# Where the transfers that stack the last layer's keys stand in the DMA queue of the third mixture

### What does this kernel compute?

```python
# third mixture (L = 2): 8 experts, 256 -> 1024 -> 256, each token goes to 2 of them
xs = xf[tok]
h = jax.nn.gelu(jax.lax.ragged_dot(xs, w1, tokens_per_expert), approximate=False)
ys = jax.lax.ragged_dot(h, w2, tokens_per_expert)
ys = ys * flat_w[order][:, None]
out = jnp.zeros_like(xf).at[tok].add(ys)
...
# fourth attention (L = 3): 16 heads of 16
q = split_heads(query @ Wq.T + bq)
k = split_heads(key @ Wk.T + bk)
v = split_heads(value @ Wv.T + bv)
scores = jnp.einsum('bhqd,bhkd->bhqk', q, k) / np.sqrt(HEAD_DIM)
weights = jax.nn.softmax(scores, axis=-1)
out = jnp.einsum('bhqk,bhkd->bhqd', weights, v)
```

### What does the change do?

In the loop of SyncE's program over the mixtures, the wait for the split keys and the 16 stacking transfers now stand ahead of the loop over e for L = 2. For L = 0 and L = 1 they stay behind the load of e = 3.

```diff
     for L in range(LAYERS - 1):
+        if L == 2:
+            sp.wait_ge(M.k_parts.sem, M.k_parts.at("3"))
+            stack_keys()
         for e in range(E):
 
             wait_used(sp, M, L, e)
             load_expert(*divmod(L * E + e + SLOTS, E))
-            if e == 3:
+            if L < 2 and e == 3:
 
                 sp.wait_ge(M.k_parts.sem, M.k_parts.at(str(L + 1)))
                 stack_keys()
```

### Where does the old version spend its time?

One profiled execution on the slowest core, in us unless ns is written; L12 is line 12 of the kernel. 1 busy time (PEld: TensorE's weight loads), 2 busy tenths in 40 slices (PEclk: granted clock), 3 DMA queues, 4 the chain that ended last, 5 costly groups with the idle time before them and its releaser, 6 DMA issues.

```text
span 554.9 us, 10489 instructions; the slowest of 8 cores (547.5 to 554.9 us)
## 1 busy us (share of the span) xinstructions
PE 490.2 (88%) x4092; PEld 394.6 (71%) x4092; DVE 300.9 (54%) x753; ACT 234.2 (42%) x611; POOL 62.9 (11%) x49
## 2 busy tenths in 40 slices
PE   2999999889999998897999968999797699997695
PEld 2988778578999986776899957776353258775552
DVE  3658867263334357784632376872864256764622
ACT  3541554322212228685222225765354243865221
POOL 0400000050000019232300000001600000000000
PEclk9999999987999999799789997999898899999699
DMA  7620200890649990000025999800069999705171
GB/s 210 200 96 1 96 2 13 291 288 13 216 146 178 125 308 2 1 2 2 1 82 193 138 124 366 317 4 1 1 210 333 165 170 360 270 3 178 50 266 54
DMA packets 18159, 75.94 MB, mean 137 GB/s; under 512 B 4148, under 2 KB 11653, under 8 KB 13248
## 3 DMA queue, kind: packets, MB, share of 16 engines
q1 hardware_dynamic: 18112, 75.28, 50.1%
HBM read 66.20 MB, written 0.20 MB: 120 GB/s over the span
## 4 chain that ended last, share of the span: by engine, by line
PE 74%; DVE 9%; ACT 7%; DMA 5%; issue 4%; SPq 0%; DVEq 0%; ACTq 0%
PE ring L659 36%; PE ring L674 10%; PE wide L916 8%; PE wide L786 6%; DMA expert_slots<-in_experts 4%; PE wide L812 3%; PE wide L805 2%; PE wide L997 2%; ACT weights L1246 2%; PE ring L1128 1%; PE wide L899 1%; DVE queries_or_hidden L1588 1%; DMA first_matrices<-in_wk 1%; PE ring L736 1%; DVE negmax L1580 1%
## 5 line engine op out<-in xcount | busy, mean ns | idle before, releaser
L674 PE MATMUL ring<-ident,weights 100*121 100x100 f32 x384 | 66.4, 283 | 6.3 <-ACT weights L1246 5.2
L674 PEld LDWEIGHTS ring<-ident,weights 100*121 100x121 f32 x384 | 54.3, 189 | 13.7 <-ACT weights L1246 10.7
L1588 DVE COPY queries_or_hidden<-ring 121x300 f32<-121x300 f32 x96 | 44.4, 464 | 23.4 <-PE ring L674 22.7
L1580 DVE TENSOR_REDUCE negmax<-ring 100x1 f32<-100x361 f32 x96 | 48.9, 524 | 12.2 <-PE ring L659 11.8
L1246 ACT ACTIVATE weights<-scores_kept,negmax 100x361 f32<-100x361 f32 x64 | 38.0, 594 | 34.2 <-DVE negmax L1577 32.8
L1193 ACT ACTIVATE queries_or_hidden<-ring 121x300 f32<-121x300 f32 (+3 forms) x69 | 30.5, 445 | 45.7 <-PE ring L659 36.5
L659 PE MATMUL ring<-xnT,first_matrices 128*128 128x200 f32 x224 | 46.2, 372 | 1.2 <-ACT xnT L1193 0.7
L659 PEld LDWEIGHTS ring<-xnT,first_matrices 128*128 128x128 f32 x224 | 44.5, 217 | 2.0 <-ACT attended_or_weights L1310 1.1
L1246 ACT ACTIVATE weights<-ring,negmax 100x361 f32<-100x361 f32 x64 | 35.9, 565 | 15.1 <-DVE negmax L1580 15.1
L2163 POOL TENSOR_TENSOR x<-x,bo 100x512 f32<-100x512 f32 x5 | 7.1, 1427 | 279.4 <-DVE xn L1544 258.4
L812 PE MATMUL wide<-ident 128*128 128x112 bf16 x360 | 37.6, 225 | 0.0
(11 more groups left out here) (287 smaller groups left out, 937.5 us busy)
## 6 DMA issues: line engine op xcount, KB each, us to landing
first_matrices<-in_experts SPq DMA_DIRECT2D x8, 2048.0 KB, 19.6
expert_slots<-in_experts SPq DMA_DIRECT2D x6, 2048.0 KB, 26.8
keys<-weights SPq DMA_DIRECT2D x48, 180.5 KB, 17.2
first_matrices<-in_experts SPq DMA_DIRECT2D x4, 1536.0 KB, 7.0
expert_slots<-in_experts SPq DMA_DIRECT2D x4, 1536.0 KB, 10.6
first_matrices<-in_experts SPq DMA_DIRECT2D x4, 1024.0 KB, 14.1
expert_slots<-in_experts SPq DMA_DIRECT2D x4, 1024.0 KB, 12.7
matrices<-in_matrices SPq DMA_DIRECT2D x3, 1280.0 KB, 16.2
```

Source lines behind the costliest of these rows:

```text
L674: op = pe.transpose(o, i, ident[0:rows, 0:rows])
L1580: dve.tensor_reduce(M.negmax[:, hh:hh + 1], source, AX.X, ALU.max, negate=True, apply_absolute_value=L == 1)\
L1588: dve.tensor_copy(M.probsT[:, hh % 4, :], bank(M, name)[0:KP, 0:KT * S]).then_inc(done.sem, done.one(name))
```

### How long did it take before?

| | |
|---|---|
| median of 3 runs | 557.62 us (557.18 the lowest) |
| profiled execution | 557.09 us |
| its span, slowest core (3); the other cores | 554.9 us; 547.5 to 554.4 us |
| mean granted TensorE clock of core 3 | 0.931 |
| TensorE (PE) busy | 490.2 us, 88% |
| VectorE, ScalarE, GpSimd busy | 54%, 42%, 11% |
| DMA queue share of 16 engines over the span | 50.1% |
| chain that ended last | PE 74%, DVE 9%, ACT 7%, DMA 5% |
| transfers `keys<-weights`, all three layers | 48, 180.5 KB each, median 17.2 us to landing |
| `first_matrices<-in_experts`, `expert_slots<-in_experts` of 2048 KB | 8 and 6; 19.6 and 26.8 us to landing |

### What was predicted before the run?

Bound: DMA delivery of pass 2 and 3 weights in the third mixture. The stack's 23 us, less 8 idle and 6.5 already paid, gives about 8.5, less 1 for clock: 557.6 plus 7.5, predicted 565.0 us (560.0 to 569.5).

### What happened to the run time?

New time over old: 1.0205, so slower.

The changed kernel took 570.04 us, median of 4 runs (567.56 to 572.43); the kernel before took 558.04 us, median of its 4 runs, of which one was disturbed (593.93) and is left out of the ratio. The ratio is 1.0205, 95% interval 1.0172 to 1.0238: slower, by 11 to 12 us. Whether it is slower by more than 2% the interval leaves open.

What follows compares the result with a forecast made beforehand.

Steps and rivals of the forecast that it cites:

- That the landing of the weights sets the pace of the mixture, and that the stack fills an empty stretch but is longer than it: Third mixture, second half: weights for passes 2 and 3 set the pace; early stack fills 8 us idle before the load.
- The stack's own time, 23 us: Stacking transfers in the third mixture: 2.96 MB at perhaps 130 GB/s hold the engines about 23 us, 398.5 to near 421.
- The four half-sets behind it, 26 us: Weights for passes 2 and 3, following the stack: 8.4 MB at 320 GB/s, some 26 us.
- The start of pass 3 is the landing of its weights, at 447.5 to 448 us: Third mixture: 421 plus 26 puts the landing at 447.5 to 448, moving pass 3's start from 439.35 by about 8.5 us.
- About 6.5 us of the time before had already gone to the stack: Kernel before: half-sets alone would be in by 433, so about 6.5 us to 439.35 went to stacking issued from 418.25.
- One microsecond off, for the lowered clock: Third mixture: 1 us taken off, as one long wait replaces two and TensorE loses less to a lowered clock.
- The earlier keys bring nothing: Stacked keys of the last layer: not waited for before, so their earlier arrival brings nothing.
- The strongest way to the other side, the stack alone at 240 GB/s in 12 us: Rival: stack on idle engines runs at twice the rate; pass 3 starts some 3 us sooner, kernel takes 554.5 us.

### Why was the prediction right about the sign and short in size?

The prediction was 565.0 us (560.0 to 569.5), +7.5 us; measured were 570.04 us and a ratio of 1.0205, which on its base of 557.6 us is 569.1 us, +11.5 us.

**The main cause, shown.** The 16 transfers that stack the last layer's keys are 2.96 MB in rows of 1444 bytes. Put first in the queue they held all 16 DMA engines for 27 us. The 4.2 MB of weights for pass 2 of the third mixture stood behind them, and the 4.2 MB for pass 3 behind these. On core 3 the second matmul group of pass 2, which needs all its weights, moved from 24.7 to 40.8 us after the split of the keys. With the same bytes sent from the same place in the queue in 12 transfers with rows of 5776 and 8664 bytes, which took 14.5 us, the loss was gone (ratio 0.9997); with the stack between the two loads instead it was 3.5%; with half the stack behind the loads it could not be measured (1.0024); with the stack left out the kernel was 1.0% faster than before.

**That the landing of the weights sets the pace of the mixture, and that the stack fills an empty stretch but is longer than it:** right, as the kernels with the stack left out, halved, moved and in long rows all show. The Trainium skill's page "DMA: Bandwidth & Descriptors", section "Two DMAs through the same engine are not ordered", says that within one queue of one engine descriptors start in order. By that rule the weights must wait for the stack, and the trace agrees: 111 GB/s until 420 us, 416 GB/s from 425 us. The kernel with the stack between the loads shows that the 16 engines do not pass such a border together: its second group of pass 2 came 4.5 us late on core 3 and 3.6 us in the mean of 8 cores.

**The stack's own time, 23 us:** this is the term of the sum that was mis-sized. It measured 27.1 us from the first row to the last (26.8 to 27.4 on the 8 cores), 4.1 us more, and the kernel's time was missed by 4.0 us. The 120 GB/s were read rightly: in that stretch of the first mixture nothing but such rows was on the engines. But the same rows moved 108 to 115 GB/s in the changed kernel. In the third mixture of the kernel before, also nearly alone, they moved from 127 to 161 GB/s:

```profile
435.00:440.00 5.00, 0.65 (x8) 0.40 (x12) 0.61 (x2) 0.62 (x1) 0.00 (x0) 0.88 1.04 127
...
445.00:450.00 5.00, 5.00 (x77) 2.40 (x69) 3.46 (x10) 3.36 (x7) 0.00 (x0) 0.94 1.08 161
```

There the engines took them up behind loads and not together: the first row starts 35.0 us after the split, the last half-set lands at 42.2. After the change idle engines took them up at once. Why the rate differs stays open.

**The four half-sets behind it, 26 us:** right. On core 3 they were in 25.6 us after the last row of the stack (28.5 to 54.1 us after the split).

**The start of pass 3 is the landing of its weights, at 447.5 to 448 us:** the path held, the size had the 4 us of the stack missing. That forecast is 50.4 to 50.9 us after the split; measured were 54.1 us on core 3 and 53.4 us in the mean. TensorE's second group of pass 3, which reads the second of its two half-sets, followed at 54.8 us on core 3 and 53.7 us in the mean. The prediction did not follow the landing of pass 2, which moved even further, by 16.3 us in the mean. From there the work of pass 2 has to be done in series, 14.0 us on core 3, and it ended within about a microsecond of the last landing: on core 3, 0.7 us after it. With the long rows the work behind the landing of pass 2 was the later of the two on 7 of 8 cores. The prediction also called the group at 439.35 us the start of pass 3; it is its second group, the first had started at 432.27 us with its half-set already there. That slip does not change the sum.

**About 6.5 us of the time before had already gone to the stack:** too much. With the stack left out the second group of pass 3 came 4.1 us earlier on core 3 (38.2 instead of 42.3 us) and 3.0 us in the mean. Without the stack, too, the four half-sets landed at 38.2 us on core 3, and not at the 35.9 us (433) of the prediction. The sum does not hang on the name, as it compares two landing times.

**One microsecond off, for the lowered clock:** right in sign, for another reason. TensorE did not pause less often: in passes 1 to 3 core 3 now had three pauses of over 1 us (4.95, 7.22 and 1.20 us) where it had two before (3.54 and 4.66 us), beside a pause of 4.0 us at the key split in both kernels. But they lie earlier. Pass 2 ran its first groups at 1.2 GHz (granted clock 0.50 in 435 to 440 us), in matmul groups of 1.93 us instead of 1.05; pass 3 then ran at full clock, where the kernel before started its second group at 1.93 us. In the mean of 8 cores the shift fell from 12.9 us at the second group of pass 3 to 11.0 us at the end of the mixture, of the 11.5 in the kernel's time.

**The earlier keys bring nothing:** right. From the end of the mixture to the end of the kernel core 3 took 98.7 us before and 99.8 us after.

**The strongest way to the other side, the stack alone at 240 GB/s in 12 us:** it moved 110 GB/s. Even with long rows it was 204 GB/s.

**Not foreseen, and covered:** TensorE stalled for 4.65 to 4.96 us inside pass 1 on all 8 cores. Pass 1 ended 9.0 us later on core 3, but then TensorE waited another 7.22 us for the weights of pass 2, so without the stall it would have waited longer for the same landing. The load of pass 3 went out later too, with the engines full of pass 2's bytes (DMA share 0.98 in 425 to 430 us). That the stall adds nothing is argued from these rows; that a loss does not need it is shown by the kernel with the stack between the loads, which has no such stall and is slower.

### What carries over to other kernels?

An empty stretch of a DMA queue is worth only as much as the traffic put there is short: before a transfer is moved ahead of loads, compare its time on the engines with the stretch that it is to fill, and count what it already ran beside at its old place. Take that time with a margin when it was measured elsewhere in the kernel: here the same rows moved between 108 and 161 GB/s in different places. When a load is pushed back, follow every landing that the compute waits for, not only the last: the first one carries the work behind it in series. Where the transfer has to stand early, sending half of it early took the loss away. A form that runs through the engines in half the time did so too, but with its data not in the order that the scores need, so it shows the cause and is no finished version.

### What did the runs show of the hardware that was not expected?

**The same 2.96 MB between the same two tiles moved at 110 or at 204 GB/s.** Rows of 1444 bytes took 213 ns each on an engine when the stack started on idle engines, within 1 ns of it on all 8 cores. In the kernel before, where they followed loads, the same rows took 145 to 191 ns in the mean of a core, so 213 ns is no fixed price of such a row. Rows of 8664 and 5776 bytes took 561 ns in the mean of 7701 bytes. Two things differ between the forms: the length of a row, and the partitions that one transfer writes, 16 against 32. Length alone does not fit well, as rows of 5776 and 8664 bytes ran at the same 14.0 and 13.7 bytes per ns. An estimate by the partitions fits better: 110 GB/s over 16 is 6.9 GB/s per partition written, 204 over 32 is 6.4. Neither is shown. The Trainium skill's page "DMA: Bandwidth & Descriptors", section "Why small descriptors are slow (HBM only)", says that transfers from SBUF to SBUF do not suffer from short descriptors; these runs do not decide against that.

**A full set of DMA engines can go with a stall of TensorE where it waits for no data.** The stall sits in the middle of a group of 16 matmuls, 13 before and 3 after it, and the profile names no releaser:

```profile
411.29 1.03 PE L662 MATMUL ring<-wide_values,queries_or_hidden 128*32 128x256 f32 x13
417.27 1.06 PE L662 MATMUL ring<-wide_values,queries_or_hidden 128*32 128x256 f32 x3 [4.95 <-issue]
```

The trace has two packets of the instruction queues in this stretch on all 8 cores: one of 16384 bytes, which starts 17.6 to 18.0 us after the key split and takes 1.7 us, and one of 8192 bytes, at 18.6 to 19.1 us, of 1.1 us. TensorE goes on 21.0 to 21.5 us after the split. In the kernel before, the first two such packets came 6.6 to 9.9 and 8.0 to 10.5 us after the split, when the weights' queue was empty or had just begun, and no stall is seen. With half of the stack ahead they came at 13.5 to 14.0 us, near the end of that half, and the gap at the same matmul was 0.26 to 1.73 us. The reading is that the fetch of instructions stood behind the stack's rows; it is argued from these times and was not tried by itself. The Trainium skill's page "Runtime: NRT & Kernel Launch", section "Instruction fetch mechanics", says that a sequencer refills its instructions in blocks of 16 KiB through a DMA queue of its own, at a cost that is mostly hidden. The size agrees with the trace (33 packets, 0.54 MB, is 16.4 KB each); if the reading is right, the cost was not hidden in this stretch.
